# Layer 1's scan inside the expert stage: the product with C on GpSimd, the product with B into PSUM, chunks of two states

**Profile.** The page is one execution under the profiler, slowest core; times in us unless marked ns, Lnnn a source line. Parts: engine busy times, 40 slices in busy tenths (PEclk is TensorE's granted clock), DMA queues, the critical chain, the costliest instruction groups (busy, mean ns, idle before and its releaser), DMA issues.

```text
span 2129.1 us, 26428 instructions
## 1 busy us (share of the span) xinstructions
PE 1910.1 (90%) x10514; PEld 1147.9 (54%) x10514; DVE 1551.5 (73%) x1321; ACT 1054.3 (50%) x1428; POOL 504.0 (24%) x222
## 2 busy tenths in 40 slices
PE   3998997998887699989998999999946999999999
PEld 1777776777686355545554555455523444444444
DVE  3777866866865799999999999999975545433333
ACT  3786686685774355545554555455523223312222
POOL 1689578468583000010000000100000000000000
PEclk8999998999997799999999999999967999999999
DMA  4113214214112811151125111511122111121111
GB/s 162 63 48 133 86 43 159 93 36 151 61 36 65 330 55 55 56 217 55 55 97 215 55 55 50 222 55 55 45 84 79 60 42 38 59 99 60 60 59 39
DMA packets 92574, 185.69 MB, mean 87 GB/s; under 512 B 10994, under 2 KB 27634, under 8 KB 88370
## 3 DMA queue, kind: packets, MB, share of 16 engines
q1 hardware_dynamic: 92466, 184.20, 24.8%
HBM read 152.32 MB, written 31.85 MB: 87 GB/s over the span
## 4 chain that ended last, share of the span: by engine, by line
PE 39%; DVE 39%; issue 7%; ACT 7%; POOL 5%; DMA 2%; SPq 1%; DVEq 0%; ACTq 0%; POOLq 0%
PE ps L755 25%; DVE st L1494 12%; DVE st L1509 6%; DVE st L1500 6%; PE ps L650 5%; DVE st L1343 3%; POOL st L1686 3%; DVE pool L1528 2%; PE ps L670 2%; DVE x_sb L1536 2%; DVE pool L1515 2%; PE ps L576 1%; ACT pool L1173 1%; POOL bc L1677 1%; ACT dA L1023 1%
## 5 line engine op out<-in xcount | busy, mean ns | idle before, releaser
L755 PE MATMUL ps<-pool 128*128 128x512 f16 x3840 | 849.5, 380 | 47.5 <-DVE x_sb L1536 21.9
L755 PEld LDWEIGHTS ps<-pool 128*128 128x128 f16 x3840 | 374.6, 98 | 495.0 <-DVE x_sb L1536 31.1
L1686 POOL TENSOR_TENSOR st<-st,bc 128x1024 f32<-128x1024 f32 x128 | 315.9, 2472 | 173.2 <-DVE st L1343 172.8
L1343 DVE TENSOR_TENSOR_SCAN st<-dA,ps 128x1024 f32<-128x1024 f32 x128 | 291.5, 2280 | 83.5 <-PE ps L670 72.8
L650 PEld LDWEIGHTS ps<-bc,x_sb 128*128 128x128 f32 x2048 | 260.2, 203 | 65.8 <-issue 48.0
L1494 DVE TENSOR_TENSOR_SCAN st<-dA,st 128x2048 f32<-128x2048 f32 x64 | 283.5, 4430 | 1.7
L650 PE MATMUL ps<-bc,x_sb 128*128 128x128 f32 x2048 | 271.8, 289 | 10.3 <-DVE st L1343 9.1
L1141 ACT ACTIVATE dA<-pt,negA 128x511 f32<-128x511 f32 x256 | 161.8, 709 | 194.0 <-DVE st L1494 182.1
L1737 POOL TENSOR_TENSOR pt<-pt 128x512 f32<-128x512 f32 x16 | 49.0, 3065 | 766.4 <-DMA pt<-prep 766.4
L1023 ACT ACTIVATE dA<-x_sb,negA 128x511 f32<-128x511 f32 x256 | 170.0, 713 | 82.6 <-DVE st L1343 82.2
L1162 ACT ACTIVATE pool<-ps,b1s 128x512 f32<-128x512 f32 x128 | 87.7, 686 | 190.1 <-DVE pool L1528 176.8
(11 more groups left out here) (143 smaller groups left out, 2006.8 us busy)
## 6 DMA issues: line engine op xcount, KB each, us to landing
pool<-in_w SPq DMA_DIRECT2D x33, 1024.0 KB, 5.4
bc<-bc SPq DMA_DIRECT2D x32, 1024.0 KB, 10.2
bc<-bc SPq DMA_DIRECT2D x32, 512.0 KB, 4.3
pool<-in_W1T SPq DMA_DIRECT2D x9, 1024.0 KB, 7.7
bc<-in_W3T SPq DMA_DIRECT2D x9, 1024.0 KB, 9.9
pt<-prep SPq DMA_DIRECT2D x16, 512.0 KB, 6.2
pool<-w2h SPq DMA_DIRECT2D x16, 512.0 KB, 4.8
pool<-in_inw SPq DMA_DIRECT2D x8, 512.0 KB, 3.8
```

Source lines behind the costliest of these rows:

```text
L755: ins = mm(out, wt[a], tok[b], start=(first and m == 0), stop=(last_k and m == 2))
L1343: V.tensor_tensor_scan(flat(h0[:, m % NH]), flat(dA0[:, m % ND]), ps[:, o:o + 2 * L], 0.0, ALU.mult, ALU.add).then_inc(scan_done, 1)
L1686: G.tensor_tensor(h0[:, m % NH, :, :], h0[:, m % NH, :, :], cb0[:, NS * c:NS * c + NS, :], ALU.mult).then_inc(c_done, 1)
```

**Old kernel.**

- time, median of 3 (lowest, highest): 2130.95 us (2126.66, 2132.68)
- profiled execution: time, span: 2130.89 us, 2129.1 us
- busy over the span: PE / DVE / ACT / POOL: 1910.1 / 1551.5 / 1054.3 / 504.0 us
- the same as shares: 90% / 73% / 50% / 24%
- mean granted TensorE clock: 0.955 of full speed
- chain that ended last, by engine: PE 39%, DVE 39%, issue 7%, ACT 7%, POOL 5%, DMA 2%
- DMA, mean over the span: 87 GB/s

**Task.**

```python
def step(state, inp):                      # over 512 time steps; state: 4 x 512 x 16
    d, b, c, u = inp
    dA = jnp.exp(d[..., None] * A)
    state = state * dA + (d * u)[..., None] * b[:, None, :]
    y = jnp.einsum('bdn,bn->bd', state, c)
    return (state, y)
...
# layer 0's feed-forward block
_, sel = jax.lax.top_k(router_logits.sum(axis=0), TOP_K)          # 2 of 8 experts
h = jax.nn.gelu(jnp.einsum('nd,kdf->knf', x, w1s) + b1s[:, None, :])
y = jnp.einsum('knf,kfd->knd', h, w2s) + b2s[:, None, :]
out = jnp.einsum('nk,knd->nd', rw, y)
...
x = x + jnp.tanh(g_xattn[0]) * _L0_xattn_ref(ctx_1024, _layernorm(x), ...)
x = x + jnp.tanh(g_ffn[0]) * _L0_ffn_ref(_layernorm(x), ...)
x = x + jnp.tanh(g_xattn[1]) * _L1_xattn_ref(ctx_1024, _layernorm(x), ...)
x = x + jnp.tanh(g_ffn[1]) * _L1_ffn_ref(_layernorm(x), ...)
```

**Change tried.** Layer 1's scan in the expert stage goes in chunks of two states (128x1024 elements) instead of four. The product with B stays on VectorE but is written to a PSUM bank pair, from which the scan reads it; the product with C goes to GpSimd. GpSimd's multiply for a chunk is released when VectorE reaches the scan of the next chunk. The exponentials have four buffers and are all issued after the up half of a unit, the states have three. TensorE adds up each chunk two chunks later. The up tiles use two PSUM banks instead of four, and the bias b2 is added two tiles per unit instead of eight at the start of an expert.

```diff
+ND1, NH1 = 4, 3
...
+    dA1 = v(sc, 0, ND1 * NS * L, "p (s n t) -> p s n t", s=ND1, n=NS)
+    b2b = v(sc, ND1 * NS * L, 2 * L, "p (s t) -> p s t", s=2)
+    h1 = v(sc, (ND1 + 1) * NS * L, NH1 * NS * L, "p (s n t) -> p s n t", s=NH1, n=NS)
...
+    BANK_DOWN, BANK_Y, BANK_BX = 2, 5, 6
+    bx1 = v(ps, 512 * BANK_BX, NS * L, "p (n t) -> p n t", n=NS)
+    PAIRED, SUM_LAG = (), 2
...
# TensorE
+            pe.wait_ge(c1_done, m + 1)
+            for n in range(1 if c in PAIRED else NS):
                 for t in range(TT):
-                    last = mm(bank[7][:, t * P:t * P + P], st[:, c % 2, n, t * P:t * P + P], ident[:, :],
+                    last = mm(bk[:, t * P:t * P + P], h1[:, m % NH1, n, t * P:t * P + P], ident[:, :],
                               is_transpose=True, start=False, stop=True, skip_group_check=True)
-            last.then_inc(st_free[c % 2], 1)
+            last.then_inc(sum1_done, 1)
+
+        def sums_after(p):
+            if p % 2 and p // 2 - SUM_LAG + NCH * w >= 0:
+                sum_chunk(p // 2 - SUM_LAG + NCH * w)
...
-                            pe.wait_ge(h_full, 8 * w + 4 * g + f - 4 + 1 + CR_HID)
+                            n = FT * g + f
+                            pe.wait_ge(h_full, 8 * w + n - 2 + 1 + CR_HID)
                             for kd in range(KD):
-                                last = mm3(bank[f][:, :], [w1g[:, a, kd, f * P:f * P + P] for a in range(2)],
+                                last = mm3(bank[n % 2][:, :], [w1g[:, a, kd, f * P:f * P + P] for a in range(2)],
                                            [xT[:, a, kd, g * L:g * L + L] for a in range(2)], kd == 0, kd == KD - 1)
                             last.then_inc(up_done, 1)
-                            if g == 0 and f == 1 and w:
-                                sum_chunk(4 * w - 1)
-                            if g == 1 and f == 2:
-                                sum_chunk(4 * w)
+                            sums_after(n)
...
# ScalarE
+        for c in range(ND1):
+            exps(c)
         for j in range(NB):
             for k in range(NG):
                 w = 4 * j + k
-                exps(j, k, 0)
-                exps(j, k, 1)
                 split_hi(w2_in, 16 * w + 16, w2g[:, 0], stage, down_done, 8 * w + CR_DOWN, w2_hi)
...
                 split_hi(w1_in, 16 * w + 32, w1g[:, 0], stage, up_done, 8 * w + 8 + CR_UP, w1_hi)
-                exps(j, k, 2)
-                exps(j, k, 3)
+                for c in range(NCH * w + ND1, min(NCH * w + ND1 + NCH, STEPS)):
+                    exps(c)
...
# VectorE
+        def b_times(m):
+            u, c = m // NCH, m % NCH
             if c == 0:
-                dve.wait_ge(q1_ready, ET * b + et + 1)
+                dve.wait_ge(q1_ready, u + 1)
+            if u % ET == 0:
+                dve.wait_ge(bc_in[c // 2], 32 * (u // ET) + 32)
+            if m:
+                dve.wait_ge(scan1_done, m)
+            V.tensor_tensor(bx1, pt[:, u % 2, 2:3, :].to_broadcast([P, NS, L]), bc[:, 0, NS * c:NS * c + NS, :], ALU.mult).then_inc(bx1_done, 1)
+
+        def scan(m):
+            dve.wait_ge(dA1_done, m + 1)
+            dve.wait_ge(bx1_done, m + 1)
+            if m >= NH1:
+                dve.wait_ge(sum1_done, m - NH1 + 1)
+            V.tensor_tensor_scan(flat(h1[:, m % NH1]), flat(dA1[:, m % ND1]), flat(bx1), 0.0, ALU.mult, ALU.add).then_inc(scan1_done, 1)
...
+                def add_b2(w, t):
+                    dve.wait_ge(b2_in, 16 * j + 16)
+                    dve.wait_ge(evac_done, 8 * w + CR_EV)
+                    xt = x_sb[:, HTILES * (1 - hf) + t, :]
+                    V.scalar_tensor_tensor(out=xt, in0=b2b[:, i], scalar=cf(t, cbias), in1=xt, op0=ALU.mult, op1=ALU.add).then_inc(b2_used, 1)
...
+                    for c in range(NCH):
+                        m = NCH * w + c
+                        b_times(m)
+                        if c < FT:
+                            if c == 0:
+                                lo_weights(w2_hi, w + 1, w2g, w2_lo)
+                            for f in ((2 * c - 1, 2 * c) if c else (0,)):
+                                lo_hidden(w, f // FT, f % FT)
+                            if c in (1, 3):
+                                add_b2(w, 2 * k + c // 2)
+                        if c == FT:
+                            dve.wait_ge(b2_used, 2 * w + 2)
+                            lo_hidden(w, 1, FT - 1)
+                            lo_weights(w1_hi, w + 2, w1g, w1_lo)
+                        dve.sem_inc(port_left, 1)
+                        scan(m)
+                        if c >= FT:
+                            evac(w, 2 * (c - FT))
+                            if c < NCH - 1:
+                                evac(w, 2 * (c - FT) + 1)
+                    evac(w, 2 * FT - 1)
...
# GpSimd
+        def times_c1(m):
+            u, c = m // NCH, m % NCH
+            if u % ET == 0:
+                gp.wait_ge(bc_in[c // 2], 32 * (u // ET) + 32)
+            gp.wait_ge(scan1_done, m + 1)
+            gp.wait_ge(port_left, min(m + 2, STEPS))
+            h = h1[:, m % NH1, :, :]
+            ins = G.tensor_tensor(h, h, bc[:, 1, NS * c:NS * c + NS, :], ALU.mult)
...
+            ins.then_inc(c1_done, 1)
+
+        q1(0)
+        for m in range(STEPS):
+            times_c1(m)
+            if m % NCH == 4 and m // NCH + 1 < NB * ET:
+                q1(m // NCH + 1)
```

More of the change, by code:

```diff
@@ L90, in build @@
     bc = sb("bc", [P, 2, DS, L])
-    dA = sb("dA", [P, 2, CH, L])
-    st = sb("st", [P, 2, CH, L])
+    sc = sb("sc", [P, 16 * L])
     pt = sb("pt", [P, 2, 3, L])
@@ L131, in build @@
     diagB = v(bcf, DS * L, DS * L, "p (n k t) -> p n k t", n=DS, k=TT)
[L132 to L135, removed]
+    dA0 = v(sc, 0, ND * NS * L, "p (s n t) -> p s n t", s=ND, n=NS)
+    h_in = sc[:, 3072:3584]
+    h_f32 = sc[:, 3584:4096]
     h_f16 = h_f32.bitcast(F16).rearrange("p (a d) -> p a d", a=2)
-    h0 = st[:, :, :, :].rearrange("p s n t -> p (s n t)").rearrange("p (s n t) -> p s n t", s=NH, n=NS)
+    h0 = v(sc, 4096, NH * NS * L, "p (s n t) -> p s n t", s=NH, n=NS)
+    st = v(sc, 4096, 2 * TT * L, "p (s n t) -> p s n t", s=2, n=TT)
+    dA1 = v(sc, 0, ND1 * NS * L, "p (s n t) -> p s n t", s=ND1, n=NS)
+    b2b = v(sc, ND1 * NS * L, 2 * L, "p (s t) -> p s t", s=2)
+    h1 = v(sc, (ND1 + 1) * NS * L, NH1 * NS * L, "p (s n t) -> p s n t", s=NH1, n=NS)
     ptf = pt[:, :, :, :].rearrange("p s a t -> p (s a t)")
@@ L172, in build @@
     h32 = v(pool, 14336, 2 * L, "p (s t) -> p s t", s=2)
-    b2b = h32[:, 0]
     bch = bcf.bitcast(F16)
@@ L218, in build @@
     bc_in = [sem(f"bc_in{c}") for c in range(NC)]
[L219 to L223, removed]
+    dA1_done, bx1_done, scan1_done, c1_done, sum1_done = (sem(n) for n in ("dA1_done", "bx1_done", "scan1_done", "c1_done", "sum1_done"))
+    dA1_zero, port_left = sem("dA1_zero"), sem("port_left")
     diag_ready = sem("diag_ready")
@@ L241, in build @@
     out_sem = sem("out_sem")
-    CR_BANK, CR_ONE, CR_TWO, CR_ST, CR_UP, CR_HID, CR_DOWN, CR_EV = ET, 1, 2, 1, 2 * FT, FT, 2 * TT, 3 * TT
+    CR_BANK, CR_ONE, CR_TWO, CR_UP, CR_HID, CR_DOWN, CR_EV = ET, 1, 2, 2 * FT, FT, 2 * TT, 3 * TT
     opening = [(up_done, CR_UP), (h_full, CR_HID), (hid_lo, CR_TWO), (w1_lo, CR_ONE), (w2_lo, CR_ONE), (cw_lo, CR_ONE),
-               (down_done, CR_DOWN), (evac_done, CR_EV), (b2_used, CR_ONE), (g_z, CR_BANK), (g_added, CR_ONE), (g_xT, CR_BANK),
+               (down_done, CR_DOWN), (evac_done, CR_EV), (g_z, CR_BANK), (g_added, CR_ONE), (g_xT, CR_BANK),
                (c_up, CR_UP), (c_full, CR_TWO), (c_lo, CR_TWO), (c_down, CR_DOWN), (c_evac, CR_EV)]
-    opening += [(s, n) for g, n in ((dA_free, CR_ONE), (p_ready, CR_TWO), (st_free, CR_ST)) for s in g]
     G_Y, G_X, G_BANK = FT, FT, 7
@@ L439, in unit_load @@
             if n >= 2:
-                sp.wait_ge(st_free[1], 2 * (n - 2) + 2 + CR_ST)
+                sp.wait_ge(sum1_done, NCH * (n - 1))
             sp.dma_start(pt[:, et % 2, 0:2], d["prep1"][b, 0:2, et].rearrange("a p t -> p a t")).then_inc(pt_in1[et % 2], 16)
@@ L448, in bc_load @@
         def bc_load(b, c):
-            sp.wait_ge(p_ready[c % 2], 8 * (b - 1) + 2 * (ET - 1) + c // 2 + 1 + CR_TWO)
+            if b:
+                sp.wait_ge(c1_done, NCH * (ET * b - 1) + 2 * c + 2)
             for a in range(2):
@@ L487, in _ @@
                 sp.wait_ge(hid_lo, 32 * j + CR_TWO)
+                if j >= 2:
+                    sp.wait_ge(b2_used, 2 * NG * (j - 1))
                 sp.dma_start(b1s[:, :], d["b1"][bass.ds(e, 1)].rearrange("o p f -> p (o f)")).then_inc(b1_in, 16)
-                sp.dma_start(b2b, d["b2"][bass.ds(e, 1)].to_broadcast([P, DM])).then_inc(b2_in, 16)
+                sp.dma_start(b2b[:, i], d["b2"][bass.ds(e, 1)].to_broadcast([P, DM])).then_inc(b2_in, 16)
                 for k in range(NG):
@@ L759, in sum_chunk @@
         def sum_chunk(m):
-            u, c = m // NC, m % NC
-            s2 = u % 2
+            u, c = m // NCH, m % NCH
```

(69 more changed lines are left out.)

**Estimate beforehand.** TensorE was to bound the expert stage: the unit falls from 53.0 to some 50.4 us, sixteen units give 16 x 2.6 = 42 us, and 2131 - 42 = 2089 us, expected between 2073 and 2118.

**Effect.** The kernel now needs 3.7% more time.

The changed kernel takes 2209.78 us (2208.05 to 2210.86), the kernel before 2130.53 us beside it: a ratio of 1.0373 (95% interval 1.0355 to 1.0391), slower by 79 us. The profiled execution's span is 2207.6 us, 78.5 us more than before; from the first expert matmul to the last copy of layer 1's sums the trace counts 932.8 us after and 854.1 us before, so the whole difference lies in the expert stage.

The account below looks back on a forecast made before the run.

Parts of the forecast that it names:

- The step that failed: Expert stage, layer 1: GpSimd's 2.37 us multiply is released at a scan's start, so VectorE and GpSimd holding each other up is unlikely.
- The other half of that sentence: A scan reading its second operand from PSUM stays at 2.28 us beside GpSimd's multiply, as in the first stage.
- the way to the other side: Expert stage: GpSimd and VectorE hold each other up, 1.6 us per multiply, unit 58 us, kernel about 2,211 us; slower: 0.08.
- The price of VectorE's work: Expert stage: eight scans and eight products 27.4 us, other work 15.3 us; VectorE 43 us a unit, 45 with waits.
- That TensorE becomes the bound: Expert stage: with VectorE at 43 us a unit, TensorE bounds it; the unit falls from 53.0 to some 50.4 us.
- the need of a unit fed without a pause: Expert stage, TensorE: 261 of a unit's 264 matmuls in a 50 us window, so about 50.6 us a unit.

**Why the prediction was wrong: the multiply was not released where the scan starts.**

The main cause: GpSimd's multiply by C and VectorE's instructions with two SBUF inputs (the products with B, the low halves, the bias adds) stop each other, and the changed kernel starts the multiply while VectorE still has such instructions ahead of the scan. It cost VectorE 12.3 us per unit of the expert stage, more than the 9.2 us of products that left it, and VectorE stayed the bound: the kernel went from 2130.5 to 2209.8 us. With only the release moved, so that GpSimd waits for those instructions to finish, the kernel took 2080.2 us; with the multiply left where it was but cut to two elements, which leaves the rest of the states unmultiplied, it took 2077.6 us.

- The step that failed: the prediction held a collision unlikely because the multiply "is released at the start of a scan that reads its second operand from PSUM". The increment does stand right in front of the scan in VectorE's program. But it is an instruction of its own, and VectorE's queue carries it out as soon as it gets there, with the waits in front of it met, while the instructions issued before it are still waiting or running: in the trace the multiply began at 1145.16 us, two low halves and a bias add before the scan at 1150.05. In the down half it began at the end of the previous scan, one product with B too early. The Trainium skill, VectorE: DVE Perf Modes, section "Two Vector instructions with no wait between them", counts a semaphore operation among the instructions that the sequencer handles alone; that start at 1145.16 agrees.
- The other half of that sentence, that such a scan is not slowed, was right but hardly shown: in the rows from the first stage the multiply (388.14 to 390.51 us) and the scan (from 390.12 us) overlap for 0.39 us only. With the release moved they overlap for 2.05 us, and the scan still takes 2.28 us.
- That the two engines hold each other up was in the prediction, as the way to the other side: a 1.27 us multiply had stretched a scan with two SBUF inputs by 0.86 us, eight multiplies of 2.37 us a unit, stretching in proportion, were priced at 13 us, and the time at 2,211 us. Measured were 12.3 us and 2209.8 us. The mechanism was right, though it was not the scans that were stretched; the chance of 0.08 for a slower kernel rested on the release that failed. That the time fits to 1 us is luck: the unit took 57.3 us and not 58, which is 11 us less over sixteen units, and 10 us at the ends of the stage, which were not in the sum, make up for it. The Trainium skill, SBUF — State Buffer, section "SBUF: two separate sides", says that the port pair the two engines share is an exclusive lock for the whole instruction, for a VectorE instruction with two SBUF inputs against a GpSimd one that reads SBUF. The trace agrees: a product with B that met a multiply under way ended 1.09 us behind the multiply's end, and evacuations and scans with an operand in PSUM kept their 0.7 and 2.28 us.
- The price of VectorE's work was right as long as nothing collides: predicted 43 us a unit; with the release moved it was busy 44.4 of 50 us, and a unit took 49.2 us (268 matmuls in 50 us, 264 to a unit), so 43.7 us.
- That TensorE becomes the bound was right for the kernel with the release moved (TensorE busy 50.0 of 50 us), not for the one that was predicted. Its unit entered the sum at 50.4 us, below the 50.6 us that the prediction itself gave as the need of a unit fed without a pause. That 50.6 divides a window of 50 us by its 261 matmuls, pauses included; the 48.65 us in which TensorE was busy there give 48.65 x 264 / 261 = 49.2 us, and 49.2 us is what the kernel with the release moved needs. The 1.2 us are 19 us over sixteen units, but that kernel lies only 9 us below the predicted 2089 us: its expert stage fell from 854.1 to 802.7 us, 51 us instead of the 16 x 3.8 = 61. The ten missing us lie at the ends of the stage, where the changed kernel lost ten too.
- TensorE's lost time between the up and the down tiles (93 us of waiting over the stage, and a granted clock of 0.93 instead of 1.00) looks like a second cause, and the bank order like its source. It was a consequence: with the multiply cut to two elements, and banks and order as they were, this gap and the low clock are gone (TensorE busy 50.0 of 50 us at a granted clock of 1.00).
- Moving the product with C off VectorE is the part that pays. With it put back on VectorE, the other parts of the change kept, the kernel took 2145.5 us, 0.6% more than the kernel before.

The 12.3 us a unit were read from instruction times, and the runs bear them out by removing them (129.6 us of time for the release alone, which includes the waits of TensorE that hung on it); how they split between up and down half was read from the trace alone and no run took one half away. Nor was it tried what the release by the queue costs against no release signal at all.

**What to carry to other kernels.**

Work moved from VectorE to GpSimd is priced together with what VectorE runs beside it: list which of its instructions have two SBUF inputs, and let the GpSimd instruction run only beside the others. A signal that is to say "this engine has come this far" has to hang on the completion of an instruction (the increment of the last one ahead), since an increment that stands alone in the queue goes out before the work in front of it is done. And when an instruction's mean time grows while its shape does not, look in the timeline at what the neighbouring engine did in that very stretch, before looking for waits.

**What the runs showed of the hardware.**

- A lone semaphore increment on VectorE's queue had released GpSimd 4.9 us before the instruction that follows it in the program started, past two low halves and a bias add that stand before it.
- The exclusion works both ways and for the rest of an instruction: the multiply took 2.36 us beside PSUM-reading instructions, 3.15 us when a product with B was under way as it started; beside a multiply a low half of 0.69 us took 2.85 us, a product with B of 1.23 us took 2.45 us.
- On GpSimd the multiply of 128x1024 takes 2.36 us, on VectorE 1.28 us; the slower engine is worth it here, 2080.2 against 2145.5 us, since the 2.36 us fit beside a scan of 2.28 us.
- After a stall of 6.29 us TensorE's granted clock was 0.55 over the next four us, and 12 matmuls took 4.53 us instead of 2.75: another 1.8 us on top of the stall itself.
